# A gated MLP stage whose first batch is prepared inside the attention stage before it

### What does this kernel compute?

```python
attn = attn.reshape(b, n, N_HEADS * HEAD_DIM)
x = x + (attn @ Wout + bout)                       # attention's output projection
...
w_gu = _dequant_fp4(gate_up_packed, gate_up_scales, GROUP_SIZE)
w_down = _dequant_fp4(down_packed, down_scales, GROUP_SIZE)
gate_up = jnp.einsum('bsh,oh->bso', _layernorm(x), w_gu)
gate, up = (gate_up[..., :I], gate_up[..., I:])
h = jax.nn.silu(gate) * up
y = jnp.einsum('bsi,hi->bsh', h, w_down)
x = x + y / jnp.sqrt(jnp.mean(y * y, axis=-1, keepdims=True) + EPS)
```

### Which lines change?

Batch 0's rows for the MLP are normalised, turned through the ring of score banks and split into high and low parts in the last steps of attention's batch 3; their statistics are taken at that batch's start. The scales of the gate and up weights are fetched in attention's first batch, the last quarter of codes is converted before attention ends, and the bias of batch 3 is added there too. In the MLP, units start at once; batch 3's heads are turned between the two units of pair 0, and its four out projections stand between the units of pairs 1 to 4. The first down product comes in pair 5; pairs 5 to 10 do nine of them, one or two each. The buffer of gated products holds 8 pairs instead of 4, and the down weights come in two groups of transfers, 3 blocks and then 8.

```diff
--- before.py
+++ after.py
+        ffT = xo[:].rearrange("p c s -> p (c s)").bitcast(F16).rearrange("p (w c s) -> p w c s", w=2, c=DT)
+        s_gu16 = heads[:, 0, 0:DT * 11].bitcast(F16).rearrange("p (j g) -> p j g", g=DT)
...
+                if b == B - 1 and s == FF_AT:
+                    order.extend((b, "ff", t) for t in range(NT))
...
+                    elif kind == "ff":
+                        pe.wait_ge(marks[of]["lo_done"], NT + n + 1)
...
+                def turn_ff(t):
+                    pe.wait_ge(xn_done, NT + t + 1)
+                    out = claim(pe, ("ff", t))
+                    for c in range(DT):
+                        mm = nc.tensor.transpose(out[:, c * P:(c + 1) * P], xn[:, t, c * P:(c + 1) * P], ident[:])
+                    mm.then_inc(turned, 1)
...
+                    if last and s == FF_AT:
+                        for n in range(NT):
+                            turn_ff(n)
...
+                    if last:
+                        act.wait_ge(marks[0]["mv_done"], 3)
+                        nc.scalar.activation(rstd4[:, 0], mv4[:, 0, :, 1:2], ACT.Sqrt).then_inc(marks[0]["rooted"], 1)
+                        act.wait_ge(marks[0]["rstd_done"], 2)
+                        nc.scalar.activation(mv4[:, 0, 0, 1:2], rstd4[:, 0, 0, :], ACT.Exp, scale=0.0)
...
+                    if last and g == NG and kt == 0:
+                        keep_codes(nc, act, late, B - 1)
...
+                def ff_stats():
+                    dve.wait_ge(marks[1]["added"], NT)
+                    for t in range(NT):
+                        chain.mark(nc.vector.bn_stats(stats[:, t, :], X4[:, 0, t, :]))
+                    chain.wait()
+                    for t in range(NT):
+                        chain.mark(nc.vector.bn_aggr(mv4[:, 0, t, :], stats[:, t, :]))
+                    chain.wait()
+                    nc.vector.tensor_scalar(mv4[:, 0, :, 1:2], mv4[:, 0, :, 1:2], LN_EPS, None, ALU.add).then_inc(marks[0]["mv_done"], 1)
+                    dve.wait_ge(marks[0]["rooted"], 3)
+                    nc.vector.reciprocal(rstd4[:, 0], rstd4[:, 0]).then_inc(marks[0]["rstd_done"], 1)
+
+                def ff_normalise(t):
+                    if t == 0:
+                        dve.wait_ge(marks[0]["rstd_done"], 2)
+                        dve.wait_ge(turned, NT)
+                    nc.vector.tensor_scalar(xn[:, t, :], X4[:, 0, t, :], mv4[:, 0, t, 0:1], rstd4[:, 0, t, :], ALU.subtract, ALU.mult).then_inc(xn_done, 1)
+
+                def ff_parts(t):
+                    turned_row = bank(("ff", t)).rearrange("p (c k) -> p c k", c=DT)
+                    high, low = (ffT[:, w, :, t * P:(t + 1) * P] for w in range(2))
+                    dve.wait_ge(turned, NT + t + 1)
+                    if t == 0:
+                        dve.wait_ge(o_proj, NT)
+                    nc.vector.tensor_copy(high, turned_row).then_inc(hi_done, 1)
+                    dve.wait_ge(hi_done, NT + t + 1)
+                    nc.vector.tensor_tensor(low, turned_row, high, ALU.subtract).then_inc(lo_done, 1)
+
                 def rotate_next():
...
-                    if kt == 2 and NG - 2 <= g < NG:
+                    if not last and kt == 2 and NG - 2 <= g < NG:
                         decode(g - NG + 2)
+                    if last and s == EARLY - 2:
+                        for t in range(NT):
+                            ff_normalise(t)
+                        decode(0)
+                    if last and s == FF_AT:
+                        for t in range(NT):
+                            ff_parts(t)
+                        decode(1)
...
-    LAG, HT = 2, 4
+    LAG, HT = 2, 8
     AHEAD = JT - NT
+    SOON = 3
+    FIRST_DOWNS = {5: (0,), 6: (1, 2), 7: (3,), 8: (4, 5), 9: (6,), 10: (7, 8)}
...
-                for k in range(PER):
-                    sp.dma_start(Wd[k:P:PER].bitcast(I32), ins["downT"].rearrange("(g j) o -> j g o", j=P // PER)).then_inc(down_in, 16)
-                sp.dma_start(s_d[:].rearrange("p g o -> p (g o)"), ins["down_scales"].rearrange("g o -> (g o)").partition_broadcast(P)).then_inc(down_in, 16)
+                for done, js in zip(down_in, (slice(0, SOON), slice(SOON, JT))):
+                    for k in range(PER):
+                        sp.dma_start(Wd[k:P:PER, js].bitcast(I32), ins["downT"].rearrange("(g j) o -> j g o", j=P // PER)[:, js]).then_inc(done, 16)
+                    sp.dma_start(s_d[:, js].rearrange("p g o -> p (g o)"), ins["down_scales"][js].rearrange("g o -> (g o)").partition_broadcast(P)).then_inc(done, 16)
...
-                for t in range(NT):
-                    nc.gpsimd.tensor_tensor(X4[:, B - 1, t, :], X4[:, B - 1, t, :], bout[:], ALU.add).then_inc(biased, 1)
...
-                    turn_heads(t)
-                project_out(0)
-                project_out(1)
-                for t in range(NT):
-                    turn(0, t, t)
-                project_out(2)
-                project_out(3)
                 for J in range(B * JT):
                     unit(J, 0)
+                    if J == 0:
+                        for t in range(NT):
+                            turn_heads(t)
+                    elif J <= NT:
+                        project_out(J - 1)
                     unit(J, 1)
                     if turned_in(J):
                         turn_ahead(J)
-                    if J >= LAG:
-                        down_product(J - LAG)
+                    for done in FIRST_DOWNS.get(J, ()) if J < JT else (J - LAG,):
+                        down_product(done)
                 for J in range(B * JT - LAG, B * JT):
                     down_product(J)
 
...
-                row_stats(0, range(NT))
-                variances(0)
-                invert(0)
-                normalise(0, range(NT))
-                dve.wait_ge(scales_in, 16)
-                nc.vector.tensor_copy(s_gu[:], s_gu16[:]).then_inc(consts, 1)
-                add_projection(0)
-                add_projection(1)
-                for t in range(NT):
-                    low_part(0, t, t)
-                add_projection(2)
-                add_projection(3)
-                dve.wait_ge(consts, 1)
                 for b in range(B):
...
+                        if w == 1 and 1 <= b * JT + j <= NT:
+                            add_projection(j - 1)
```

More of the change, by code:

```diff
@@ L1105, in stage_attention @@
         KEYS_AT, BIAS_AT = 1, 5
+        FF_AT = STEPS - 4
         BACK_AT = {0: 2, 6: 1}
@@ L1151, in batch @@
             h_turned, xo_done, o_proj, added = (None if first else p_.sem(n) for n in ("h_turned", "xo_done", "o_proj", "added"))
-            biased, key_work, keys_done = (p_.sem(n) if b + 1 < B else None for n in ("biased", "key_work", "keys_done"))
+            key_work, keys_done = (p_.sem(n) if b + 1 < B else None for n in ("key_work", "keys_done"))
+            biased = p_.sem("biased")
+            last = b == B - 1
             readded, rstd_done, weighted = (p_.sem(n) if first else None for n in ("readded", "rstd_done", "weighted"))
@@ L1189, in batch @@
                               rot_done=rot_done, nm_done=nm_done, o_turned=o_turned, rstd_done=rstd_done, consts=consts,
-                              biased=biased, keys_done=keys_done))
+                              biased=biased, keys_done=keys_done, added=added, mv_done=mv_done, rooted=rooted))
             def claim(pe, item):
@@ L1293, in on_sync @@
                     sp.dma_start(bout[:], ins["bout"].partition_broadcast(P)).then_inc(wout_in, 16)
+                    sp.dma_start(s_gu16, ins["gate_up_scalesT"].rearrange("(j p) g -> p j g", p=P)).then_inc(wout_in, 16)
                 else:
@@ L1344, in out_product @@
                     if t == 0 and c == 0 and b == 1:
-                        pe.wait_ge(wout_in, 32)
+                        pe.wait_ge(wout_in, 48)
                     if c == 0:
@@ L1656, in rotate_first @@
                         low_parts(dve, k)
+                def ff_stats():
[23 more added lines that the diff above has]
+                    nc.vector.tensor_tensor(low, turned_row, high, ALU.subtract).then_inc(lo_done, 1)
                 def rotate_next():
+                    if last:
+                        ff_stats()
                     if b == 1:
@@ L1667, in on_vector @@
                     rotate_first()
+                    dve.wait_ge(wout_in, 48)
+                    nc.vector.tensor_copy(late.s_gu[:], s_gu16)
                 else:
@@ L1731, in add_bias @@
                 def add_bias():
-                    pool.wait_ge(wout_in, 32)
+                    pool.wait_ge(wout_in, 48)
                     for t in range(NT):
@@ L1779, in on_gpsimd @@
                         prepare_keys(m - KEYS_AT)
-                    if b + 1 < B and m == BIAS_AT:
+                    if m == BIAS_AT:
                         add_bias()
@@ L1834 @@
     bout: object
+    s_gu: object
     vals: object
@@ L1844, in late_tiles @@
```

(78 more changed lines are left out.)

### What did one profiled run look like?

One profiled execution on the slowest core, in us unless ns is written; L12 is line 12 of the kernel. 1 busy time (PEld: TensorE's weight loads), 2 busy tenths in 40 slices (PEclk: granted clock), 3 DMA queues, 4 the chain that ended last, 5 costly groups with the idle time before them and its releaser, 6 DMA issues. The chain is left out here.

```text
span 1575.4 us, 18514 instructions
## 1 busy us (share of the span) xinstructions
PE 1402.0 (89%) x5788; PEld 555.9 (35%) x5788; DVE 1279.1 (81%) x1874; ACT 847.2 (54%) x1153; POOL 780.1 (50%) x643
## 2 busy tenths in 40 slices
PE   4899899898899568958998999999998888999998
PEld 1343333343344333323324333233333333343433
DVE  6888988988987797767997996996996797666654
ACT  3676566666544620014783575475476444656554
POOL 2998998998986261234631441350001233343342
PEclk8899999999999779977999999999999999999999
DMA  7454654555675899566414423332302300000000
GB/s 257 123 144 144 152 148 139 154 148 168 162 215 159 224 217 204 140 220 130 85 25 95 91 38 86 81 61 57 77 11 35 84 1 1 27 1 27 1 27 27
DMA packets 155440, 164.81 MB, mean 105 GB/s; under 512 B 95936, under 2 KB 95936, under 8 KB 154576
## 3 DMA queue, kind: packets, MB, share of 16 engines
q1 hardware_dynamic: 123200, 126.82, 30.7%
q0 software_dynamic: 7168, 25.17, 6.9%
q10 hardware_dynamic: 24976, 11.64, 2.8%
HBM read 140.07 MB, written 19.33 MB: 101 GB/s over the span
## 5 line engine op out<-in xcount | busy, mean ns | idle before, releaser
L1680 DVE TENSOR_REDUCE att_mx<-att_ring 128x1 f32<-128x512 f32 x512 | 320.1, 683 | 7.7 <-PE att_ring L1366 6.3
L444 POOL TENSOR_TENSOR ssm_dBu<-ssm_du,ssm_BC 128x1024 f32<-128x1024 f32 x128 | 304.0, 2386 | 20.1 <-DVE ssm_du L480 18.0
L1555 ACT ACTIVATE att_Pr<-att_psT 128x1024 f32<-128x1024 f32 x256 | 248.2, 1022 | 116.9 <-PE att_psT L1386 115.2
L294 PE MATMUL ssm_psY<-ssm_hC,ident 128*128 128x512 f32 x512 | 245.3, 612 | 16.8 <-DVE ssm_hC L500 12.1
L1947 POOL TENSOR_TENSOR mlp_both<-mlp_first,mlp_third 128x512 f32<-128x512 f32 x88 | 126.6, 1439 | 218.4 <-ACT mlp_first L2067 104.2
L394 ACT ACTIVATE ssm_dA<-ssm_delta,ssm_negA 128x512 f32<-128x512 f32 x256 | 165.0, 681 | 122.9 <-DVE ssm_hC L500 121.4
L545 DVE TENSOR_TENSOR_SCAN ssm_dA<-ssm_dA,ssm_dBu 128x512 f32<-128x512 f32 x160 | 191.9, 1217 | 30.4 <-ACT ssm_dA L394 27.9
L2181 DVE SCALAR_TENSOR_TENSOR mlp_first<-mlp_psQ,mlp_s_gu,mlp_first 128x512 f32<-128x512 f32 x176 | 131.6, 748 | 96.8 <-ACT mlp_first L2067 86.4
L2000 PE MATMUL mlp_psD<-mlp_Wd,mlp_hT 128*128 128x512 f32 x352 | 158.3, 594 | 2.9 <-DVE X L2128 2.9
L294 PEld LDWEIGHTS ssm_psY<-ssm_hC,ident 128*128 128x128 f32 x512 | 98.1, 195 | 155.2 <-issue 105.4
L1987 PE MATMUL mlp_psQ<-mlp_xh,late_Vgu 128*128 128x512 f16 x352 | 134.9, 383 | 17.3 <-DVE mlp_first L2181 14.5
(11 more groups left out here) (296 smaller groups left out, 2160.2 us busy)
## 6 DMA issues: line engine op xcount, KB each, us to landing
ssm_BC<-bc_rows SPq DMA_DIRECT2D x128, 512.0 KB, 4.9
moe_W<-in_masksT POOLq DMA_DIRECT2D x32, 512.0 KB, 9.3
late_words<-in_gate_upT SPq DMA_DIRECT2D x32, 176.0 KB, 3.9
X<-in_x SPq DMA_DIRECT2D x4, 1024.0 KB, 10.5
rows<-moe_XP SPq DMA_DIRECT2D x4, 1024.0 KB, 15.9
vals<-ssm_v_out ACTq DMA_DIRECT2D x12, 272.0 KB, 4.4
att_V<-vals SPq DMA_DIRECT2D x3, 1088.0 KB, 5.4
keys<-ssm_zs ACTq DMA_DIRECT2D x12, 256.0 KB, 4.5
```

Of the source, the lines that this page charges most:

```text
L294: nc.tensor.matmul(psY[:, w, :], ident[:], hC[:, w, g % RC, :], start=False, stop=(n == DS - 1)).then_inc(summed, 1)
L444: nc.gpsimd.tensor_tensor(dBu[:, g % RB], du[:, b % 2, hh * W:(hh + 1) * W, :], BC[:, g % RING, 0, :].unsqueeze(1).broadcast_to([P, W, S]) ...
L1555: nc.scalar.activation(Pr[:, i % NP_], psT[:, i % 2], ACT.Exp).then_inc(exp_done, 1)
L1680: nc.vector.tensor_reduce(mx[:, m % 3, qt, row_order(j)], bank(("score", i)), AX.X, ALU.max, negate=True).then_inc(maxed, 1)
```

### How fast was the old version?

| what | before |
|---|---|
| median of three runs | 1579.45 us (1576.74 to 1581.62) |
| profiled execution, its own time | 1577.26 us |
| profiled execution, span of the trace | 1575.4 us |
| TensorE busy | 1402.0 us (89%) |
| VectorE busy | 1279.1 us (81%) |
| ScalarE busy | 847.2 us (54%) |
| GpSimd busy | 780.1 us (50%) |

### What was expected?

Before unit 0 a serial head, no engine, was taken to bound; in the units after it, VectorE. 20.2 - 3 - 1.5 - 9.5, about 6 us gained, gave 1573.5 us, range 1566 to 1580.

### Did it help?

The edit saved 0.5% of the run time.

| what | before | after |
|---|---|---|
| median of seven runs each | 1579.45 us (1576.46 to 1581.65) | 1571.2 us (1569.39 to 1576.03) |
| ratio after / before | | 0.995, 95% interval 0.9936 to 0.9965 |
| profiled execution, its own time | 1577.26 us | 1574.88 us |
| profiled execution, span | 1575.4 us | 1572.9 us |
| TensorE busy | 1402.0 us | 1404.0 us |

What follows compares the result with a forecast made beforehand.

Steps and rivals of the forecast that it cites:

- Head, 20.2 us: At the MLP's start, before unit 0: moving the serial work out lets unit 0 start right after the barrier, 20 us earlier.
- Attention's end, 3 us: In attention's last steps: batch 0's rows make attention end later, its last step moving 3 us from 1209.4.
- The order of work that was named: At attention's end: VectorE turns to high and low parts, decodes its second half, normalises last heads; ScalarE's 2.54 us conversion follows.
- Slow first products, 1 to 2 us: Behind the barrier: TensorE's first work is slow, 16 turns 3.65 us against 1.91 later; unit 0 now pays 1 to 2 us.
- Pairs, 9.5 us: In batch 0's pairs of the MLP: the products and turns moved there make them 9.5 us longer in all.
- 15 us of products and 2 to 4 us of turns: Moved into batch 0's pairs, where TensorE idles 4.5 us in the first 15 and 1.6 in the next.
- TensorE would be the longer engine in pairs with two down products: In pairs 6, 8 and 10: two downs each make TensorE the longer engine; no separate size given.
- The VectorE addition in pairs 1 to 4: In pairs 1 to 4: each gets one more VectorE addition; no separate size given.
- The way named for a slower end: In the pairs: VectorE and TensorE alternate, the whole 19 us return, plus 5 us at attention's end: 1583 us; slower 0.09.

### Why was the forecast right in its direction and where its sizes were off?

The forecast was 1573.5 us, a gain of about 6 us, as 20.2 (the serial head) less 3 (attention's end), 1.5 (slow first products) and 9.5 (longer pairs). Measured were 1571.2 us and a gain of 8.25. A pair is the gate and the up unit of 128 channels; batch 0 has eleven, pairs 0 to 10.

**Main cause.** The MLP stage had begun with a serial head of 20.2 us in which no unit could run (heads turned, out projections, batch 0's rows), and the change lets unit 0 start with the barrier; 3.5 us of this come back at attention's end, 8.4 in batch 0's pairs and the one after them, 0.4 later, which leaves the 7.9 us that the profiles show from attention's last score product to the end (383.3 us before, 375.4 after). Both halves of the move are needed for the whole gain. With batch 0's rows alone made in attention, the kernel took 1583.0 us against 1580.4 for the old one, slower by a ratio of 1.0018 (1.0005 to 1.0031): attention's end cost its 3.6 us and the head was only 1.9 us shorter, because the four projections still kept TensorE busy and unit 0 waiting for 18.3 us. With the heads' turns and the projections alone moved into the pairs, the head fell to 10.2 us, the chain of batch 0's rows, and about half the gain came (ratio 0.9973, 0.9959 to 0.9987). The head was two branches side by side, and it shortens to the longer of those that are left.

**Head, 20.2 us: right.** The first TensorE row behind the barrier is now unit 0's own product.

**Attention's end, 3 us: right**, 3.5 measured. The order of work that was named is what the timeline shows: batch 0's turns and splits go ahead of the second half of decoding and of the last heads, ScalarE's exponentials wait 2.35 us for TensorE meanwhile, the last heads come 2.5 us later, and the 2.54 us conversion of codes closes the stage 1.0 us behind them.

**Slow first products, 1 to 2 us: right in kind, a little small here.** The 16 turns of heads, now in pair 0, took 3.20 us, and the eight products ahead of them ran at the lower level of the clock (granted clock 0.50, 0.58 to 0.64 us each); the first product of 0.38 us started 6.4 us after the first of all. Pair 0 grew by 4.5 us; with the projections alone moved it grew by 1.55, since there batch 0's turns took the slow time ahead of unit 0. By that difference, an estimate, the clock cost about 2.9 us in that execution. It is not constant: in the kernel with shortened downs, whose pair 0 is the same, the clock rose some 2.6 us after the first product, the 16 turns took 1.91 us, and pair 0 was 1.6 us shorter.

**Pairs, 9.5 us: too large; this is the term that was mis-sized.** Batch 0's pairs grew by 9.8 us, 6.9 without the clock's part; pair 11 behind them, which the forecast did not have, gave 1.4 back, so that 5.5 stand against the 9.5. The forecast set 15 us of products and 2 to 4 us of turns against TensorE's idle time, and named the second downs of pairs 6, 8 and 10 and one VectorE addition more in each of pairs 1 to 4. It gave no price for each; three steps of it:

- That TensorE would be the longer engine in pairs with two down products was right for pairs 6 and 8 (2.05 and 2.21 us longer) and wrong for pair 10 (0.18), which took 10.68 us before as well. With one of the two downs cut to a quarter, pairs 6 and 8 went back to 8.35 and 8.63 us, their times before the change.
- The products of the projections cost pairs 1 to 4 nothing: with 12 of the 16 left out these pairs stayed at 8.17 to 8.18 us each. TensorE's busy time there had only gone from 25.0 to 26.9 us, because three downs left these pairs as the projections came. Their price stands in pairs 6, 8 and 10.
- The VectorE addition in pairs 1 to 4 was taken as a cost; in full it is four times 0.68 us. The four pairs grew by 0.84 us together. VectorE was "busy" there partly by being held up. Its timeline in pair 1 before the change, from the gated product on, and one row from pair 10:

```profile
1241.81 0.68 DVE L2136 TENSOR_TENSOR mlp_hT<-mlp_sg,mlp_both 128x512 f32<-128x512 f32 x1
1242.41 1.49 DVE L2142 TENSOR_SCALAR mlp_td<-mlp_Wd,late_shift 128x512 int32<-128x512 int32 x1
...
1245.79 0.68 DVE L2147 SCALAR_TENSOR_TENSOR mlp_td<-mlp_td 128x512 int32<-128x512 int32 x1
1246.50 1.64 DVE L2149 SCALAR_TENSOR_TENSOR mlp_Wd<-mlp_td,mlp_s_d 128x512 f32<-128x512 f16 x1
...
1322.58 0.55 DVE L2142 TENSOR_SCALAR mlp_td<-mlp_Wd,late_shift 128x512 int32<-128x512 int32 x1
```

GpSimd's timeline in the same pair:

```profile
1242.02 1.59 POOL L1947 TENSOR_TENSOR mlp_both<-mlp_first,mlp_third 128x512 f32<-128x512 f32 x1 [2.29 <-DVE mlp_first L2181]
1246.00 1.59 POOL L1947 TENSOR_TENSOR mlp_both<-mlp_first,mlp_third 128x512 f32<-128x512 f32 x1 [2.39 <-DVE mlp_first L2181]
```

and the two engines in pair 1 after the change:

```profile
1235.64 1.49 DVE L2202 TENSOR_SCALAR mlp_td<-mlp_Wd,late_shift 128x512 int32<-128x512 int32 x1
...
1239.03 0.68 DVE L2214 TENSOR_TENSOR X<-X,mlp_psD 128x512 f32<-128x512 f32 x1
1239.24 1.27 POOL L2017 TENSOR_TENSOR mlp_both<-mlp_first,mlp_third 128x512 f32<-128x512 f32 x1 [2.39 <-DVE mlp_first L2227]
1239.62 1.44 DVE L2207 SCALAR_TENSOR_TENSOR mlp_td<-mlp_td 128x512 int32<-128x512 int32 x1
1241.09 0.69 DVE L2209 SCALAR_TENSOR_TENSOR mlp_Wd<-mlp_td,mlp_s_d 128x512 f32<-128x512 f16 x1
```

The same decoding instruction takes 0.55 us alone (at 1322.58, with no GpSimd sum under way) and 1.49 when a GpSimd sum runs; it ends 0.29 us behind that sum (1243.90 and 1243.61). In pairs 3 and 4 before the change it starts later beside the sum, takes 0.89 us, and again ends 0.29 us behind it. So its length follows the end of the sum and not its own work. After the change the addition reads PSUM and stands where VectorE had been held up, so the blocked step moves from the last decoding instruction (1.64 to 0.69) to the one before it (0.68 to 1.44) and the pair grows by 0.4 us, not 0.68. In pairs 3 and 4 a row statistic already stood in that place; the last step but one falls from 1.31 to 0.72 us, and the pairs grow by 0.02 and 0.01. The Trainium skill, "SBUF — State Buffer", section "SBUF: two separate sides", says that a VectorE instruction in a two-port mode, or with two SBUF inputs beside a GpSimd instruction that reads SBUF, and the GpSimd instruction exclude each other for a whole instruction. For two SBUF inputs these rows agree: the last decoding instruction took 1.64 us beside a sum and 0.69 without one, and the sum 1.59 us behind a gated product and 1.27 behind the addition, which has one input in PSUM. In which mode the instruction of 0.55 us ran, no run shows. A busy share counts the time held up as work.

Pair 11, the first of batch 1, is 1.4 us shorter. Before the change TensorE had one down product in pair 10 and then waited for VectorE. Its timeline there:

```profile
1322.48 0.38 PE L1988 MATMUL mlp_psQ<-mlp_xl,late_Vgu 128*128 128x512 f16 x1
1325.76 0.61 PE L1987 MATMUL mlp_psQ<-mlp_xh,late_Vgu 128*128 128x512 f16 x1 [2.90 <-DVE mlp_first L2181]
1326.16 0.64 PE L1988 MATMUL mlp_psQ<-mlp_xl,late_Vgu 128*128 128x512 f16 x1
```

Products take 0.38 us ahead of the 2.90 us of idle time and 0.61 to 0.64 behind it: the granted clock is 1.00 up to 1324 us and 0.50 from 1326 to 1328, its lower level. With two downs in pair 10 TensorE is busy through that time, its clock stays at 1.00, and the pair after it takes 6.96 us instead of 8.33. The clock carries this, and not the place of the downs: with the second down cut to a quarter TensorE rested 2.31 us there, its clock stayed at 1.00 and pair 11 took 6.96 us too, while with batch 0's rows alone moved the products fell to 0.63 us again and pair 11 took 8.65.

The way named for a slower end, engines taking turns so that all of the 19 us come back, did not happen: with TensorE's projections in them, the VectorE-bound pairs 1 to 4 grew by 0.84 us in all.

That the sum came as near as it did is in part luck. The pairs were put 4.0 us too long with pair 11 among them, and attention's end, the slow clock and a pair near the end 2.3 us too cheap together; the one error hides part of the other.

### What carries over to other kernels?

A serial head between two stages is often several branches on different engines; moving one away gains only down to the next, so find the length of each before moving work, and move all that are long. Put the moved work into the stretch where its engine idles and another bounds: here 14 us of projections went into four pairs at under 1 us, three downs having made room for them, while those downs, about 10 us, cost 4.4 us in pairs 6, 8 and 10, nearly all of it in the two where they made TensorE the longer engine. Where VectorE is full beside GpSimd, look at how the duration of one instruction varies before charging new work at full price.

### What did the runs show of the hardware that had not been expected?

In three profiles that begin the MLP with the same unit 0, the granted clock rose from 0.50 to 1.00 some 2.6, 4.7 and 6.0 us after TensorE's first product, and pair 0 took 11.1, 12.1 and 12.7 us. In the middle of the busy stage, 2.90 us without work in the kernel before were followed by products of 0.61 us instead of 0.38. A rest of 2.29 us at the end of pair 4 was followed by products of 0.38 us in the changed kernel and by 0.63 us in the kernel with shortened downs.

Of the 5 us by which the profiled execution of the changed kernel was late, 1.1 came before the turns of the expert stage and 3.3 from these 64 turns, whose code is the same. They have a median of 273 ns in four of the six profiles and 421 ns in the other two. Before:

```profile
L956 PE MATMUL moe_psO<-ident,moe_XP x64: 272/273/477, 521.6 to 540.5; 128*128 128x128 f32 x64
```

After:

```profile
L956 PE MATMUL moe_psO<-ident,moe_XP x64: 272/421/476, 522.7 to 544.9; 128*128 128x128 f32 x64
```

Two profiled spans are therefore compared from a point behind such a difference, and not from their starts.
